# Turning gathered expert rows into columns: a transposing transfer in place of TensorE and VectorE

**Trace summary.** The page is one execution under the profiler, slowest core; times in us unless marked ns, Lnnn a source line. Parts: engine busy times, 40 slices in busy tenths (PEclk is TensorE's granted clock), DMA queues, the critical chain, the costliest instruction groups (busy, mean ns, idle before and its releaser), DMA issues.

```text
span 710.5 us, 9145 instructions; the slowest of 8 cores (704.1 to 710.5 us)
## 1 busy us (share of the span) xinstructions
PE 483.9 (68%) x3210; PEld 230.1 (32%) x3210; DVE 374.9 (53%) x780; ACT 321.0 (45%) x467; POOL 268.8 (38%) x271
## 2 busy tenths in 40 slices
PE   0188889888999899998878230679999999300000
PEld 0043463333444344443334120335555555100000
DVE  4377935646899979985654570111111111155653
ACT  0010217885888788879872300112222222145444
POOL 6000204555777577767682111112222220343320
PEclk9999899999999999999999655799999999855555
DMA  8999120000111163117329999944444444366652
GB/s 209 163 169 155 26 60 1 1 1 1 45 45 46 45 105 89 46 52 123 95 73 190 186 164 171 196 147 144 127 143 134 137 134 89 115 195 192 191 179 118
DMA packets 36066, 79.94 MB, mean 113 GB/s; under 512 B 3236, under 2 KB 9636, under 8 KB 35768
## 3 DMA queue, kind: packets, MB, share of 16 engines
q0 software_dynamic: 22528, 44.87, 35.5%
q1 hardware_dynamic: 13496, 34.50, 14.0%
HBM read 82.78 MB, written 22.81 MB: 149 GB/s over the span
## 4 chain that ended last, share of the span: by engine, by line
DVE 36%; PE 33%; ACT 14%; DMA 12%; issue 4%; POOL 1%; POOLq 0%; DVEq 0%
PE mp L832 18%; DMA XG<-x1s,RI 6%; DVE AT L1130 5%; ACT ES L860 5%; DVE RS L1030 3%; DMA G4F<-xstd,GPI 3%; DVE RS L1028 3%; DVE QP L1033 3%; DVE ZP L1340 3%; DVE ZP L1337 3%; PE pv L601 3%; DVE RS L1027 3%; PE mp_t L815 2%; ACT SC L950 2%; DVE RS L1046 2%
## 5 line engine op out<-in xcount | busy, mean ns | idle before, releaser
L486 POOL TENSOR_TENSOR ES<-ES,CB 128x256 bf16<-128x256 bf16 (+1 forms) x160 | 145.7, 924 | 179.1 <-ACT ES L860 178.3
L860 ACT ACTIVATE ES<-sp 128x1024 bf16<-128x1024 f32 (+2 forms) x160 | 143.4, 956 | 53.1 <-PE sp L587 53.1
L832 PE MATMUL mp<-EW,XGT 128*128 x624 | 143.0, 383 | 0.0
L938 ACT CAST YB<-mp 128x1024 bf16<-128x1024 f32 x39 | 39.5, 1012 | 163.8 <-PE mp L832 158.2
L1330 DVE COPY XGT<-mp_t 128x1024 bf16<-128x1024 bf16 x39 | 27.0, 692 | 153.3 <-PE mp_t L815 153.3
L601 PE MATMUL pv<-ES,VB 128*128 128x512 bf16 (+2 forms) x448 | 85.9, 309 | 14.3 <-DVE AT L1130 14.3
L510 POOL DMA_INDIRECT XG<-x1s,RI x39 | 37.0, 948 | 144.2 <-PE mp_t L815 126.0
L832 PEld LDWEIGHTS mp<-EW,XGT 128*128 128x128 bf16 x624 | 60.1, 99 | 66.4 <-issue 2.8
L568 PE MATMUL wb<-XB,WQ 128*128 128x512 bf16 x256 | 60.7, 382 | 7.4 <-DVE RS L1046 2.4
L1130 DVE TENSOR_TENSOR AT<-pv,LR 64x512 bf16<-64x512 f32 x64 | 43.9, 686 | 31.8 <-ACT LR L874 30.8
L587 PE MATMUL sp<-QP,KB 64*128 64x512 bf16 (+2 forms) x448 | 55.5, 315 | 2.5 <-ACT ES L860 2.4
(11 more groups left out here) (177 smaller groups left out, 628.2 us busy)
## 6 DMA issues: line engine op xcount, KB each, us to landing
EW<-ewt POOLq DMA_DIRECT2D x8, 2048.0 KB, 40.3
ys<-YB SPq DMA_DIRECT2D x39, 256.0 KB, 2.1
XR<-xstd SPq DMA_DIRECT2D x16, 512.0 KB, 4.5
out<-SC SPq DMA_DIRECT2D x16, 512.0 KB, 4.4
XB<-xfm POOLq DMA_DIRECT2D x4, 1024.0 KB, 41.7
x1s<-AT SPq DMA_DIRECT2D x16, 256.0 KB, 2.6
WQ<-wq POOLq DMA_DIRECT2D x1, 2048.0 KB, 44.4
WO<-wo POOLq DMA_DIRECT2D x1, 2048.0 KB, 66.2
```

Source lines behind the costliest of these rows:

```text
L486: e.tensor_tensor(v, v, m, ALU.mult).then_inc(s_mask, 1)
L832: i = e.matmul(mp[a % 2][:, 512 * half:512 * (half + 1)], XGT[a % 2][:, 128 * ci:128 * (ci + 1)], EW[:, DynSlice(v + (1024 * ci + 512 * ha ...
L860: e.activation(dst, src, AF.Exp).then_inc(s_sr[n % 2], 1)
L938: e.copy(YB[a % 2][:], mp[a % 2][:]).then_inc(s_yr, 1)
```

**Old kernel.**

- time, median of 3 runs: 712.86 us (711.84 to 713.61)
- profiled execution: its time; span of its slowest core (core 3): 712.58 us; 710.5 us
- TensorE products busy, whole span: 483.9 us (68%)
- VectorE / ScalarE / GpSimd busy: 374.9 / 321.0 / 268.8 us
- products with the expert weights (L832): 624, 143.0 us
- transposes of gathered rows (L815): 312, 25.0 us
- copies of the columns (L1330): 39, 27.0 us

**Reference program.**

```python
x = layernorm(x + attention(x, ...))          # window of 256 and 4 global positions
# mixture of 8 experts, 2 for each token
logits = xf @ gate_w.T
w, sel = jax.lax.top_k(logits, 2)
w = softmax(w)
w_full = zeros((n, 8)).at[arange(n)[:, None], sel].add(w)
expert_out = einsum('nc,edc->ned', xf, expert_w)
out = einsum('ne,ned->nd', w_full, expert_out)
x = layernorm(x + out)
```

**Patch.** A transposing transfer, issued by SyncE, reads the gathered rows in XG and writes their columns into XGT. TensorE's eight transposes, VectorE's copy and the PSUM tile mp_t are no longer used for the slot tiles. The transfer of tile a waits for the gather of tile a and for the end of the products of tile a-2. In SyncE's program it stands ahead of the wait for the eviction of tile a-1. GpSimd's gather into the same XG buffer and TensorE's products now wait for the transfer's landing.

```diff
--- before.py
+++ after.py
@@ -361,8 +361,7 @@
     s_eid = sem("tile_expert_ready")
     s_ew = [sem(f"expert_landed{i}") for i in range(8)]
     s_rg = [sem(f"rows_gathered{i}") for i in range(4)]
-    s_xgt = sem("rows_transposed")
-    s_xgc = sem("row_columns_ready")
+    s_xgc = [sem(f"row_columns_landed{i}") for i in range(2)]
     s_y = sem("expert_psum_full")
     s_yr = sem("expert_psum_read")
     s_yd = [sem(f"expert_rows_stored{i}") for i in range(2)]
@@ -431,7 +430,18 @@
                 x_rows(t + 2)
             e.wait_ge(s_x1, t + 1)
             e.dma_start(x1_d[128 * t:128 * (t + 1), :], AT[:, 1024 * t:1024 * (t + 1)]).then_inc(s_x1d, 16)
+        def transposed(a):
+
+            e.wait_ge(s_rg[a % 4], 16 * (a // 4 + 1))
+            if a >= 2:
+                e.wait_ge(s_y, a - 1)
+            e.dma_start_transpose(out=XGT[a % 2][:].rearrange("p (c r) -> p c r", r=128),
+                                  in_=XG[a % 4][:]).then_inc(s_xgc[a % 2], 16)
+
+        transposed(0)
         for a in range(NS):
+            if a + 1 < NS:
+                transposed(a + 1)
             e.wait_ge(s_yr, a + 1)
             e.dma_start(y_d[128 * a:128 * (a + 1), :], YB[a % 2][:]).then_inc(s_yd[a % 2], 16)
         for t in range(NT):
@@ -506,7 +516,7 @@
 
         def gather_rows(a):
             if a >= 4:
-                e.wait_ge(s_xgt, a - 3)
+                e.wait_ge(s_xgc[a % 2], 16 * ((a - 4) // 2 + 1))
             e.indirect_dma_start(XG[a % 4][:], None, x1_d[:, :],
                                  IndirectOffsetOnAxis(ap=RI[:, R_ID + a:R_ID + a + 1], axis=0)
                                  ).then_inc(s_rg[a % 4], 16)
@@ -807,24 +817,12 @@
                          PT[:, 2 * NS * kt:2 * NS * (kt + 1)], start=(kt == 0), stop=(kt == 31))
         i.then_inc(s_ix, 1)
 
-        def gathered_transposes(a):
-            e.wait_ge(s_rg[a % 4], 16 * (a // 4 + 1))
-            if a >= 2:
-                e.wait_ge(s_xgc, a - 1)
-            for ci in range(NC):
-                i = e.transpose(mp_t[a % 2][:, 128 * ci:128 * (ci + 1)],
-                                XG[a % 4][:, 128 * ci:128 * (ci + 1)], ident)
-            i.then_inc(s_xgt, 1)
-
-        gathered_transposes(0)
         e.wait_ge(s_eid, 1)
         for a in range(NS):
-            if a + 1 < NS:
-                gathered_transposes(a + 1)
             if a < 8:
                 e.wait_ge(s_ew[a], 16)
             v = e.value_load(RI[0:1, R_EI + a:R_EI + a + 1], min_val=0, max_val=7 * EWS)
-            e.wait_ge(s_xgc, a + 1)
+            e.wait_ge(s_xgc[a % 2], 16 * (a // 2 + 1))
             if a >= 2:
                 e.wait_ge(s_yr, a - 1)
             for ci in range(NC):
@@ -1323,12 +1321,6 @@
         step(e.tensor_scalar(RF[:, R_W2:R_W2 + 16], RF[:, R_W1:R_W1 + 16], -1.0, 1.0, ALU.mult, ALU.add))
         e.wait_ge(s_v, cv.n)
 
-        for a in range(NS):
-            e.wait_ge(s_xgt, a + 1)
-            if a >= 2:
-                e.wait_ge(s_y, a - 1)
-            e.tensor_copy(XGT[a % 2][:], mp_t[a % 2][:]).then_inc(s_xgc, 1)
-
         for t in range(NT):
             st = R_ST + 8 * (t % 2)
             e.wait_ge(s_yg[t % 4], 32 * (t // 4 + 1))
```

**Effect.** Slower: a run takes 7.7% more time than it did.

The changed kernel takes 767.03 us (766.5 to 770.15), against 713.24 us for the kernel before in the same comparison: 1.0775 times, 95% interval 1.075 to 1.08. Some executions of any of these kernels fall into a slower state with a lower clock on a die: medians here are over all executions, ratios over those outside that state. The profiled execution has a span of 768.3 us on its slowest core (core 6); the cores lie between 755.1 and 768.3 us.

What follows compares the result with a forecast made beforehand. TensorE bounds the kernel before; the change puts a transfer's landing on the path. At 5 us landing, 4.83 us a tile instead of 3.90 adds 36 us, plus a few for the clock: 755 us, range 705 to 835 us.

Steps and rivals of the forecast that it cites:

- The loop: SyncE's two-tile round of products, eviction and transfer landing L: a tile takes (4.65 us + L) / 2, or 3.45 us if more.
- The forecast's +36 us: Slot tiles: added time at an estimated landing of 5 us, 4.83 us a tile against 3.90 us before.
- The landing: Transposing transfer behind the store in SyncE's queue: L of 4.2 us (+21 us) to 6.2 us (+60 us), estimate 5 us.
- the lower bound: Shortest landing expected behind the store in the same queue: 4.2 us, giving 4.43 us a tile, +21 us.
- The forecast's strongest rival: Transfer lands as fast as a store, 2.1 us; products run back to back at 3.45 us, kernel 695 us; chance 0.2.
- The clock: A TensorE that waits also showed a clock of 0.81; a few us more were added for that.
- the sum's own upper end: Slot-tile loop with a landing of 6.2 us: 5.43 us a tile, +60 us.

**Why the forecast of a slower kernel was right, and what it left out.**

The main cause: a transfer whose landing TensorE has to wait for has taken the place of 0.45 us of TensorE's time a tile. With two buffers for the columns, SyncE issues the transfer of tile a+2 only after the products, the eviction (1.02 us) and the store's issue (0.32 us) of tile a, and it lands 3.1 to 6.9 us later on the slowest core in the steady loop. A tile took 5.11 us in place of 4.03, 41 of the 57.8 us between the profiled spans. Giving the transfers four buffers and issuing them three tiles ahead, with all of them still in place, brought the kernel from 767.03 to 708.07 us and the tile to 3.57 us: it is the waiting that costs, not the transfers' work. The other 17.0 us came at the start, and the forecast had no term for them.

Point by point:

- The loop. The forecast saw it: a round of two tiles is the products, the eviction, the transfer's landing and the next products. It took half of 4.65 us plus the landing for a tile, so 4.83 us with an estimated landing of 5 us (counted from the end of the eviction). The best round of the trace, with 3.06 us from the transfer's issue, is 1.02 + 0.32 + 0.1 + 3.06 + 0.13 + 3.64 = 8.3 us for two tiles; the mean tile of 5.11 us is a round of 10.2 us. The forecast's +36 us, with a few for the clock, come close to the 41 us measured. Issuing the transfer ahead of the wait for the eviction, alone, gave 747.22 us, so the place in SyncE's order is worth 20 us of the changed kernel's 767.
- The landing. The forecast put it between a store's landing behind another store (4.2 us) and a gather's behind a store (6.2 us), and chose 5 us. The size was right: the twelve landings on the slowest core's chain from 486 to 640 us take 4.45 us from issue on average, 4.9 us from the end of the eviction, and the medians of the eight cores are 4.3 to 5.4 us from issue. The reason was not, so the size is in part luck. The fastest transfers land 3.06 us after their issue though a store was issued 0.42 us ahead of them, 3.5 us from the end of the eviction and so under the lower bound: the store ahead does not add its whole landing, as the forecast's sum had it. What lengthens the others is largely the gathers, which the landing of the transfer before sets off: with the gathers of all but the first four tiles left out the kernel took 742.11 us, and the medians of the eight cores fell to 3.1 to 3.7 us from issue.
- The other side. The forecast's strongest rival, products back to back and 695 us, needed a landing of 2.1 us, that of a plain store. With those gathers left out, a transposing transfer of 256 KB took 3.1 us and a plain store to memory 2.3 us; with gathers the transfer took 4.3 to 5.4 us. The Trainium skill, "Advanced Engine Details and Errata", section "X-Bar Transpose (TRN2)", says that these transfers are as fast as regular ones; for one transfer of 256 KB the measured 3.1 us against 2.3 us differs, and the measurement decides.
- The clock. The forecast allowed a few us for a TensorE that waits. The products with the expert weights were busy 152.1 us in place of 143.0, though 13 of their records are missing. After an idle wait of 3.46 us for columns the weight loads came every 0.43 us in place of 0.22 for 3.6 us, at a granted clock of 0.53, about the lower of the two levels (1.2 for 2.4 GHz), and the stretch from 520 to 610 us had a granted clock of 0.94 in place of 1.00.
- What was left out: the start. No term of the sum stood for the first tile, and its eviction came 17.0 us later. The rows of the first tile were there at 450.7 us (before 450.3), but the transposing transfer took 16.93 us beside the 2 MB load of the last expert. TensorE's transposes are no transfers: in the kernel before, the first three tiles were through their products beside that load and evicted at 457.0, 460.9 and 467.6 us. With the load held back until two transfers had landed, the first transfer took 3.36 us, a later one 15.71 us, and the kernel 765.67 us: the cost goes where the load goes. This term more than covers the 12 us by which the measured time lies above 755 us; the range of 705 to 835 us had room for it, though the sum's own upper end, a landing of 6.2 us, is only +60 us and so about 773 us.

**What to carry to other kernels.**

A transfer in place of engine work pays only if it is issued a whole landing ahead: count what stands ahead of it in its queue's program (here an eviction and a store) and give it buffers for as many tiles as the landing is long. Then ask what else uses the transfers' engines at that time, steady (gathers, stores) and once (a weight load): work that left an engine now waits behind them. Here the form with four buffers, issued three tiles ahead, took 0.6% less than the kernel before, and the transfers' engines were full by then (a busy share of 1.04 from 520 to 595 us).

**What was not expected of the hardware.**

- A transposing transfer of 256 KB cost about 1056 packets: the hardware queue went from 13496 to 54680 packets for 39 transfers, 10.2 MB, so about 250 bytes each. Its issue kept SyncE's queue for 1.29 us (median of 39), where a store's took 0.32 us.
- Beside a 2 MB load, such a transfer took 14.8 to 16.9 us on the slowest core in each of the five kernels with transposing transfers, against 3.1 us with little beside it.
- With no gather beside them, some transposing transfers on the slowest core still took 4.5 to 4.9 us, and others 3.1 us; no run tells why.
